# A fused graph, attention and expert block: all return loads at once, split stores, a larger ring for indirect transfers, and a closer layout

**Profile.** The page is one execution under the profiler, slowest core; times in us unless marked ns, Lnnn a source line. Parts: engine busy times, 40 slices in busy tenths (PEclk is TensorE's granted clock), DMA queues, the critical chain, the costliest instruction groups (busy, mean ns, idle before and its releaser), DMA issues.

```text
span 1141.0 us, 20689 instructions
## 1 busy us (share of the span) xinstructions
PE 1005.1 (88%) x7153; PEld 764.0 (67%) x7153; DVE 681.3 (60%) x1664; ACT 375.3 (33%) x1102; POOL 455.4 (40%) x635
## 2 busy tenths in 40 slices
PE   7999999789999999997898999999988988898840
PEld 5688987567888888854465467556655667787730
DVE  7565356778999999422476234237754575456634
ACT  3332322344555555512132022102211132564410
POOL 7275554200243443324243123123337524728770
PEclk9899999899999999999999899999998998999985
DMA  8300120004330000000500000310003203654455
GB/s 208 133 12 1 12 58 17 23 2 172 104 47 1 2 2 1 2 1 1 143 1 1 1 1 1 122 60 1 1 3 97 72 10 90 177 146 139 131 163 176
DMA packets 77070, 66.62 MB, mean 58 GB/s; under 512 B 28665, under 2 KB 73093, under 8 KB 76882
## 3 DMA queue, kind: packets, MB, share of 16 engines
q1 hardware_dynamic: 65906, 51.34, 15.8%
q0 software_dynamic: 11056, 13.90, 4.6%
HBM read 40.72 MB, written 32.81 MB: 64 GB/s over the span
## 4 chain that ended last, share of the span: by engine, by line
PE 57%; DVE 14%; POOL 10%; issue 7%; ACT 5%; DMA 4%; SPq 2%; DVEq 0%; POOLq 0%; ACTq 0%
PE bank L919 18%; PE bank L811 5%; PE bank L824 5%; PE bank L1026 4%; PE bank L952 4%; PE bank L1037 4%; PE bank L895 4%; PE bank L938 3%; POOL xs_rows L2149 2%; DMA arena<-xs_rows 2%; DVE arena L1402 2%; PE bank L788 2%; POOL work L2108 2%; DMA arena<-y_rows 2%; POOL small L2025 1%
## 5 line engine op out<-in xcount | busy, mean ns | idle before, releaser
L895 PE MATMUL bank<-arena,HsA 125*128 125x250 fp8e4 (+1 forms) x1200 | 160.5, 274 | 0.0
L919 PE MATMUL bank<-arena,tokens 125*128 125x500 fp8e4 (+2 forms) x700 | 143.8, 357 | 0.0
L919 PE MATMUL bank<-arena,HsA 125*128 125x500 fp8e4 (+2 forms) x700 | 143.0, 356 | 0.0
L2024 POOL TENSOR_SCALAR small<-small 125x1 f32<-125x1 f32 x75 | 26.8, 358 | 260.3 <-DVE small L1445 189.8
L1878 ACT ACTIVATE arena<-bank 125x500 fp8e4<-125x500 f32 (+1 forms) x175 | 95.2, 551 | 82.7 <-PE bank L876 81.4
L895 PEld LDWEIGHTS bank<-arena,HsA 125*128 125x128 f16 x1200 | 109.8, 97 | 15.2
L919 PEld LDWEIGHTS bank<-arena,tokens 125*128 125x128 f16 x700 | 68.2, 98 | 62.2 <-issue 4.2
L1402 DVE TENSOR_TENSOR arena<-arena 128x1024 f16<-128x1024 f16 x150 | 107.8, 735 | 2.0 <-PE bank L876 1.6
L919 PEld LDWEIGHTS bank<-arena,HsA 125*128 125x128 f16 x700 | 68.5, 100 | 59.5 <-issue 2.3
L1439 DVE TENSOR_TENSOR work<-bank,rows_area 125x256 f32<-125x256 f32 x75 | 31.7, 423 | 113.2 <-PE bank L952 112.3
L2099 POOL TENSOR_TENSOR small<-small 125x1 f32<-125x1 f32 x50 | 29.0, 580 | 151.2 <-DVE small L1448 151.0
(11 more groups left out here) (266 smaller groups left out, 1847.6 us busy)
## 6 DMA issues: line engine op xcount, KB each, us to landing
xs_rows<-in_x SPq DMA_DIRECT2D x2, 3125.0 KB
arena<-xs_rows SPq DMA_DIRECT2D x33, 128.5 KB, 2.7
arena<-in_L_ffn_w SPq DMA_DIRECT2D x16, 256.0 KB, 3.9
arena<-xs_rows SPq DMA_DIRECT2D x31, 128.0 KB, 3.6
ys_rows<-HsA SPq DMA_DIRECT2D x31, 128.0 KB
h_rows<-rows_area SPq DMA_DIRECT2D x5, 625.0 KB
acc_rows<-tokens SPq DMA_DIRECT2D x5, 625.0 KB
tokens<-acc_rows SPq DMA_DIRECT2D x5, 625.0 KB
```

The source lines that it names most:

```text
L895: ins = mm(bank[4 + f][:, 0:w * P], lhsT=HsA[:, i, part, f * 128:(f + 1) * 128], rhs=table(at, w, i), start=(i == 0 and part == 0), stop=( ...
L919: ins = mm(bank[b][:, 0:w * P], lhsT=hs_of(l)[:, i, part, f * 128:(f + 1) * 128], rhs=table(at, w, i), start=(i == 0 and part == 0), stop= ...
```

**Starting point.**

| what | value |
|---|---|
| median of 3 runs | 1145.73 us (1145.24 to 1151.39) |
| profiled execution, time | 1142.72 us |
| its span | 1141.0 us |
| mean granted TensorE clock | 0.96 |
| TensorE busy | 1005.1 us (88% of the span) |
| VectorE busy | 681.3 us (60%) |
| GpSimd busy | 455.4 us (40%) |
| ScalarE busy | 375.3 us (33%) |

**Task.**

```python
def _moe(tokens, router_w, w1, b1, w2, b2):
    ...
    rw, re = jax.lax.top_k(probs, TOP_K)
    ...
    for e in range(E):
        h = jax.nn.gelu(tokens @ w1[e] + b1[e], approximate=False)
        y = h @ w2[e] + b2[e]
        out = out + combine[:, e:e + 1] * y
    return out
...
x = x + _L0_ffn_ref(_layernorm(x, axis=-1)[None], ...)[0]
```

**Patch.** All 13 tiles' results are loaded without waiting for a buffer: twelve into the memory of the unit results (`yb`), one into the old buffers. The loads report to four semaphores, of 3, 3, 3 and 4 tiles. The two results of a row now lie side by side in DRAM, so a row is loaded as one piece of 2 KB. The second group's stores move to ScalarE's queue, each in two parts of 120 and 5 rows. SyncE's order of loads and stores at the change of groups is another (`stores_behind`), the ring for GpSimd's indirect transfers has 8192 bytes, and to make room the arena is shorter by 1130 words: some buffers move to `work`, and the experts' weights reach further into the table's area, so three experts instead of two are loaded late.

```diff
-        HS = NT * D
+        HS = 5270
...
-        tTt = take(128, 3, KD, P)
...
+        oh = carve(work, 2804)(128, 2, 8, 128, dt=fp16)
+        tTt = take(128, 3, KD, P)
...
+        spare = take(128, UNITS[1])
...
-        spare = carve(tTt.rearrange("p a k n -> p (a k n)"))(128, UNITS[1])
+        yb = HsA_area.rearrange("p t a d -> p (t a d)").bitcast(fp32)[0:P, 0:YS * D].rearrange("p (t k d) -> p t k d", k=2, d=D)
...
-        oh = take(128, 2, 8, 128, dt=fp16)
...
-        wbase = take(128, NT * KW)
...
+        valid = take(128, NT * KW)
+        take = carve(work, 2804)
+        wbase = take(128, NT * KW)
         wt1 = take(128, NT * KW)
         wt2 = take(128, NT * KW)
-        valid = take(128, NT * KW)
-        take = carve(arena, SCRATCH + 3 * NT * KW)
...
-        y_ld, y_back, y_acc, x_out = sems("y_ld", YG), sems("y_back", YG), sem("y_acc"), sem("x_out")
+        y_ld, y_back, y_acc, x_out = sems("y_ld", YG), sems("y_back", 4), sem("y_acc"), sem("x_out")
...
+        def both_results(t):
+            at = t - GROUPS[1][0]
+            return yb[:, at, :, :] if at < YS // 2 else yg[:, at - YS // 2, :, :]
+
+
+        BACK = [GROUPS[1][0] + GROUPS[1][1] * k // 4 for k in range(5)]
+        back_of = {t: k for k in range(4) for t in range(BACK[k], BACK[k + 1])}
...
-            y_rows = y_dram[0:2 * P * GROUPS[1][1], :].rearrange("(k n) d -> n k d", k=2)
+            y_rows = y_dram[0:2 * P * GROUPS[1][1], :].rearrange("(n k) d -> n (k d)", k=2)
 
             def load_results(t):
-
                 at = (t - GROUPS[1][0]) * P
-                if t == GROUPS[1][0]:
-                    for q in range(unit_base[1], NUNIT, YB):
-                        sp.wait_ge(*st_block(q))
-                sp.wait_ge(y_acc, t - YG + 1)
                 for r in (slice(0, WIDE), slice(WIDE, P)):
-                    sp.dma_start(yg[r, t % YG, :, :], y_rows[at + r.start:at + r.stop, :, :]).then_inc(y_back[t % YG], 16)
-
-            def store_out(t):
+                    sp.dma_start(both_results(t)[r, :, :].rearrange("p k d -> p (k d)"),
+                                 y_rows[at + r.start:at + r.stop, :]).then_inc(y_back[back_of[t]], 16)
+
+
+            def stores_behind(q):
+                if q == unit_base[1] - 1:
+                    return range(q - 4, unit_base[1] - 2)
+                if q >= unit_base[1] - 1:
+                    return [q - 2] if q - 2 < UNITS[0] else []
+                return [q - 4] if q >= 4 else []
+
+            for q in range(NUNIT):
+                load_unit(q)
+                for a in stores_behind(q):
+                    store_unit(a)
+            for t in range(GROUPS[0][1]):
                 sp.wait_ge(y_acc, t + 1)
                 sp.dma_start(out[tile_cols(t), :], x_all[:, t, :]).then_inc(x_out, 16)
-
-            for q in range(NUNIT):
-                load_unit(q)
-                if 0 <= q - 4 < UNITS[0]:
-                    store_unit(q - 4)
-            for t in range(GROUPS[0][1]):
-                store_out(t)
+            for g in range(2):
+                for q in range(unit_base[g], unit_base[g] + UNITS[g], YB):
+                    sp.wait_ge(*st_block(q))
             for t in range(GROUPS[1][0], NT):
                 load_results(t)
-                if t - GROUPS[1][0] >= YG - 1:
-                    store_out(t - YG + 1)
-            for t in range(NT - YG + 1, NT):
-                store_out(t)
             sp.wait_ge(g_bad, 1)
             slow = sp.value_load(bad[0:1, 0:1], min_val=0, max_val=1)
...
-            sp.wait_ge(x_out, 16 * NT)
+            sp.wait_ge(x_out, 16 * (GROUPS[0][1] + 2 * GROUPS[1][1]))
...
                 else:
-                    dve.wait_ge(y_back[t % YG], 32 * ((t - GROUPS[1][0]) // YG + 1))
+                    dve.wait_ge(y_back[back_of[t]], 32 * (BACK[back_of[t] + 1] - BACK[back_of[t]]))
                 dve.wait_ge(t_acc, t + 1)
                 acc = x_all[:, t, :]
-                step(v.scalar_tensor_tensor(acc, yg[:, t % YG, 0, :], wts[:, 0, t:t + 1], acc, ALU.mult, ALU.add))
-                v.scalar_tensor_tensor(acc, yg[:, t % YG, 1, :], wts[:, 1, t:t + 1], acc, ALU.mult, ALU.add).then_inc(y_acc, 1)
+                y2 = yg[:, t % YG, :, :] if t < GROUPS[1][0] else both_results(t)
+                step(v.scalar_tensor_tensor(acc, y2[:, 0, :], wts[:, 0, t:t + 1], acc, ALU.mult, ALU.add))
+                v.scalar_tensor_tensor(acc, y2[:, 1, :], wts[:, 1, t:t + 1], acc, ALU.mult, ALU.add).then_inc(y_acc, 1)
...
+            for t in range(GROUPS[1][0], NT):
+                act.wait_ge(y_acc, t + 1)
+                for r in (slice(0, WIDE), slice(WIDE, P)):
+                    act.dma_start(out[t * P + r.start:t * P + r.stop, :], x_all[r, t, :]).then_inc(x_out, 16)
...
-                g.iota(hrow[:, first:first + n, D:D + 1], pattern=[[P, n], [0, 1]], base=0, channel_multiplier=1,
+                g.iota(hrow[:, first:first + n, D:D + 1], pattern=[[2 * P, n], [0, 1]], base=0, channel_multiplier=2,
...
-                mark(g.tensor_scalar(ids, ids, float(P * GROUPS[1][1]), None, ALU.add))
+                mark(g.tensor_scalar(ids, ids, 1.0, None, ALU.add))
...
-    nc = _bacc.Bacc("TRN2", target_bir_lowering=False, num_devices=1, dynamic_dma_scratch_size=4096)
+    nc = _bacc.Bacc("TRN2", target_bir_lowering=False, num_devices=1, dynamic_dma_scratch_size=8192)
...
```

More of the change, by code:

```diff
@@ L277, in graph_block_kernel @@
         wdst = take(128, NT * KW, dt=i32)
-        wbase = take(128, NT * KW)
         wsf = take(128, NT * KW)
         wdf = take(128, NT * KW)
+        valid = take(128, NT * KW)
+        take = carve(work, 2804)
+        wbase = take(128, NT * KW)
         wt1 = take(128, NT * KW)
         wt2 = take(128, NT * KW)
-        valid = take(128, NT * KW)
-        take = carve(arena, SCRATCH + 3 * NT * KW)
+        take = carve(arena, SCRATCH + 2 * NT * KW)
         dst_all = take(P, ET, dt=i32)
@@ L1464, in fold @@
                 if k == 1:
+                    dve.wait_ge(b_tab, NT * NG)
                     step(v.tensor_tensor(folded[:, 0:n], table_words[:, 0:WORDS], part, ALU.bitwise_or))
@@ L1915, in tok_Ts @@
                     act.wait_ge(t_lg, t - 2)
-                elif t == 0:
-                    act.wait_ge(u_fill, 16 * NFILL)
                 a.activation(tTt[:, t % 3, :, :], bank[5][:, 0:KD * P].rearrange("p (k n) -> p k n", k=KD), ACT.Copy).then_inc(t_Ts, 1)
```

**After the run.** Change in run time: +1.1%.

The changed kernel takes 1159.18 us (median of 4, 1156.74 to 1163.78) against 1146.35 us: the ratio is 1.0114, with a 95% interval of 1.0092 to 1.0136. It is slower by 12.8 us by the medians. The profiled execution took 1159.95 us, its span is 1158.1 us, the mean granted clock 0.956; TensorE is busy 1013.9 us, VectorE 681.7, GpSimd 457.8, ScalarE 375.5.

What follows compares the result with a forecast made beforehand. The prediction took the hand-over between the expert groups, which starts GpSimd's transfer queue, and the tail to set the end. Its sum was +8.5 - 5.5, or +3 us: 1148.5 us, range 1139 to 1155.

Steps and rivals of the forecast that it cites:

- The order's delay of the first group's last result: At the change of groups, loads behind stores delay unit 30's store, and GpSimd's whole queue, by some 8 to 9 us.
- Units behind it lose more, but have the 8 us of slack: Second group's units come later still, at no cost, as TensorE's last unit is done about 8 us before GpSimd's queue ends.
- The tail: After the last transfer, thirteen loads at once, longer rows and split stores take 22 to 26 us: 4 to 7 saved.
- The moved buffers cost nothing on the path: Moving buffers to make room, and loading a third expert late, was priced at nothing on the path.
- The larger ring: GpSimd's indirect transfers: priced at nothing, since the last transfer started after 0.30 us idle, not after a wait for room.

**Why the prediction was wrong.**

The main cause of the slowdown is the new order of loads and stores on SyncE's queue at the change of groups. Put into the kernel before by itself it made it slower by 1.25% (0.94 to 1.56), 14 us; taken out of the changed kernel it brought 1159 us back to 1148, no different from before (ratio 0.9998, 0.9981 to 1.0015). The prediction had this mechanism, but forecast 1148.5 us in all, with 1139 to 1155 as range; the measured 1159 lies outside. Its sum was +8.5 for the order, -5.5 for the tail, nothing for layout and ring.

**The order's delay of the first group's last result: right in kind, somewhat small.** Forecast were 8 to 9 us, from a load behind a store that holds TensorE up by 4.4 us in a turn, twice. Measured from the first unit (ScalarE's first copy of one) to GpSimd's first gather were 105.6 us after and 106.7 with the order alone, against 95.7 before: +9.9 to +11.0. The five other traces with the old order lie between 93.8 and 98.0, so these are sure to about 2 us. What was left out is the clock. After each wait of 3.3 us for a load the products of the turn took 1.73 to 1.91 us instead of 1.06 and 1.03, 1.5 to 1.7 us more in a turn; a load that landed in 2.1 us instead of the 3.2 that were reckoned gave a part of it back. From result to result the two turns took 7.0 and 7.15 us (1025.30 to 1032.30 to 1039.45), where 2.0 are usual: 5.0 and 5.15 us lost, not 4.4. The windows of the changed kernel at that place (length, busy us and number of instructions of TensorE, its weight loads, VectorE, ScalarE and GpSimd, granted clock, DMA share, GB/s):

```profile
1020.00:1024.00 4.00, 4.00 (x30) 3.68 (x30) 2.24 (x4) 2.94 (x8) 0.00 (x0) 1.00 0.30 99
1024.00:1028.00 4.00, 1.04 (x6) 0.59 (x4) 1.82 (x3) 1.11 (x3) 0.00 (x0) 1.00 0.32 98
1028.00:1032.00 4.00, 3.66 (x14) 2.81 (x14) 0.00 (x0) 1.50 (x4) 0.00 (x0) 0.60 0.02 4
1032.00:1036.00 4.00, 0.71 (x5) 0.66 (x5) 1.12 (x2) 0.18 (x1) 0.00 (x0) 0.93 0.22 66
1036.00:1040.00 4.00, 3.20 (x12) 2.30 (x10) 0.42 (x1) 1.32 (x4) 0.00 (x0) 0.62 0.00 0
```

The granted clock is 0.60 and 0.62 in the stretches of the two turns, most of it at the lower of its two levels (1.2 GHz). Measured over the waits and turns themselves it is 1.00 through the first wait (1025.05 to 1028.34), 0.57 over the turn behind it (to 1032.05), 0.97 through the second wait (to 1035.35) and 0.56 over the second turn (to 1039.20): here TensorE has its full clock while it stands idle, and about half of it when the load has come. With the order alone the same four stretches have 0.93, 0.59, 0.93 and 0.59. The Trainium skill's page "TensorE: Matmul & The Clock Gate" (Part 1, What's actually happening) has an idle TensorE fall to half its clock and regain it by activity. These rows agree, but show each fall only as the wait ends and each return only as the turn ends.

**"Units behind it lose more, but have the 8 us of slack": this step failed.** The forecast let the second group's units come later at no cost, since their last result was ready about 8 us before GpSimd took it. The third turn, in front of unit 33, is delayed as well, and GpSimd's queue, which alternates gathers with results of the second group, ran into it. The waits of that queue before, from 1023 to 1110 us (what waited, for what: us in total, times, longest):

```profile
POOL arena L2164 <- DVE tokens L1628: 1.6, 1, 1.6
POOL y_rows L2169 <- DVE HsA L1606: 1.2, 4, 0.3
```

and after, from 1042 to 1133 us:

```profile
POOL arena L2182 <- DVE tokens L1642: 7.7, 7, 1.9
...
POOL y_rows L2187 <- DVE HsA L1619: 3.0, 4, 2.1
```

The gathers have four buffers, and VectorE empties one only at a fixed place in the order of units, which had fallen back by more than the queue had: counted from the first unit, the second group's first result (VectorE's addition for unit 31, at 1046.72 us, before at 1022.77) came 14.5 us later than before, the first gather 9.9. First gather to last result transfer took 89.7 us after and 89.5 with the order alone, against 85.7 before and 84.9 with the order undone. The slack was read at the end of the queue, where results wait for GpSimd; at its start GpSimd waits for the units. That is 4 us more than forecast, and none of the slack was used up: the last result was ready 7.9 us before the last transfer started, before the change and after it.

**The tail: right.** Forecast were 4 to 7 us saved. From the last result transfer to the end the kernel took 25.8 us after and 25.4 with the order undone, against 32.1 before: 6 to 7 us. In those stretches DMA moved 207 and 210 GB/s against 165, and between its first and last addition VectorE waited three times, 1.55 us in all (0.20, 0.46 and 0.89), where it had waited before nine of the tiles for 0.76 us or more. How much of this the loads issued at once, the longer rows, the second queue and the split stores each bring was not tested.

**"The moved buffers cost nothing on the path": this step failed.** Layout and ring alone cost 0.45% (0.22 to 0.69), the layout with the old ring 0.47% (0.30 to 0.64): 5 us. Some 4 of them lie in the stage in which the table is built (185.5 or 185.6 us in the five traces with the new layout, 181.5 in both with the old), and moving a single buffer in the kernel before brought them: between 300 and 470 us GpSimd's two row operations went from 1045 to 1161 and from 674 to 795 ns, VectorE's two beside them from 840 to 920 and from 478 to 570 ns. GpSimd's 237 ns a tile are 4.0 us over the stage's 17 tiles, and ScalarE, which takes their result, waited for it longer by the same 4.0 us, 33.8 instead of 29.8. For this move no instruction was added, only addresses changed. Where the remaining 1 us lies was not found; the traces differ by more than that from one execution to the next. The Trainium skill's "SBUF — State Buffer" (SBUF: two separate sides) says that VectorE and GpSimd share a pair of ports, which one holds for a whole instruction while the other waits. That the operations of both engines grow together fits this, but no run here shows the lock itself. Why the new place is worse stays open: whether all areas behind the arena moved by a multiple of 64 bytes or not made no difference, and single operands were not moved.

**The larger ring: right that it brings nothing to the end.** The kernel with the new layout alone took 1153.39 us with the ring of 4096 and 1153.06 with 8192 bytes. The scatters' gaps did go, but the gathers wait for the stored results and not for the scatters.

In all: +14 for the order (10 and 4), +5 for the layout, -6 for the tail are +13 us, where 12.8 were measured. That they meet so closely is in part luck: by its interval the order alone is worth 11 to 18 us, the layout 2.5 to 8. In the forecast's sum the order stood at 8.5 and the layout at nothing.

**What to carry to other kernels.**

In a queue that is worked in order, a store ahead of a load makes the load wait for whoever produces the store. If that producer needs the load two stages earlier, each such pair costs a full turn of the pipeline (here 7 us instead of 2), so price it by following one datum round the loop, and price the idle engine's clock too. Slack read at the end of a queue is not the slack at its start. A move of buffers is not free by itself: compare the mean lengths of the unchanged operations of both layouts, on the engines that run side by side, before the gain elsewhere is counted.

**What the runs showed of the hardware.**

- Unchanged operations became longer when the layer's weights, bias, gain and shift lay 3000 bytes lower in the same area: two of GpSimd's by 237 ns together, two of VectorE's beside them by 80 and 92 ns. The stage took 185.5 to 185.6 us in six traces (five with the new layout, one with the one buffer moved) instead of 181.5 in two.
- The ring for indirect transfers has a wait of its own, shown in the profile only as "issue": with 4096 bytes four scatters of 50 started after gaps of 2.4 to 4.7 us in each of four traces, with 8192 bytes one, after 3.3 to 3.4 us, in each of four.
- TensorE's products after a wait of 3.3 us took 1.73 to 1.91 us instead of 1.03 to 1.06: the granted clock was 1.00 and 0.97 over the two waits, and 0.57 and 0.56 over the turns behind them.
